# Splitting the first query weights head by head over three engines, in a fused attention and expert kernel

## The edit

Piece 0 of the first weights holds heads 0 to 3. Before, ScalarE copied all four heads in one instruction and VectorE subtracted all four in one. Now ScalarE copies heads 0 and 1 one by one, then the four tiles of turned rows, then heads 2 and 3. VectorE subtracts heads 0 and 1, and GpSimd subtracts heads 2 and 3 ahead of its wait for the rotation tables. The Gelu of the experts' first biases moves from ahead of the copies to step t = 5. No transfer is added or moved in the program. SyncE's load of piece 2 still waits until all four heads of piece 0 have their low half.

```diff
@@ -127,7 +127,7 @@
         block = ctx.enter_context(nc.Block())
 
 
-        FOLD_AT = (-1, 0)
+        FOLD_AT, GELU_AT = (-1, 0), 5
         FA = NP // len(FOLD_AT)
 
         own = range(1, H, 2)
@@ -197,15 +197,15 @@
             for n, to in rotation.items():
                 act.dma_start(to[:], w[n]).then_inc(rotation_loaded, 16)
 
-            act.wait_ge(s["b1_loaded"], 16)
-            act.activation(e_sb["gelu_b1"][:, :], e_sb["b1"][:, 1:CH], ACT.Gelu)
-
             act.wait_ge(wq_loaded[0], 16)
-            act.activation(wq[0][:, 0, :, :], wq_raw[0], ACT.Copy).then_inc(s["wq_high_ready"], HG)
+            for h in range(2):
+                act.activation(head_weights(h, 0), raw_weights(h), ACT.Copy).then_inc(s["wq_high_ready"], 1)
             for i in range(NT):
                 act.wait_ge(s["rows_turned"], i + 1)
                 act.activation(xt[0][:, :, i * P:(i + 1) * P], tile_ps[i][:, 0:D].rearrange("p (c r) -> p c r", c=DC),
                                ACT.Copy).then_inc(s["xt_high_ready"], 1)
+            for h in range(2, HG):
+                act.activation(head_weights(h, 0), raw_weights(h), ACT.Copy).then_inc(s["wq_high_ready"], 1)
 
             def keep_quarter(n):
                 act.wait_ge(s["omap_folded"], n + 1)
@@ -227,6 +227,9 @@
                     act.wait_ge(s["big_done"], h + 1)
                     until(act, s["turned_ready"], h - 1)
                     act.activation(crossed[h % 2][:, :, :, :], big_ps[h % 2][0:QC, :, :].rearrange("p c (b s) -> p c b s", s=S), ACT.Copy).then_inc(s["big_ready"], 1)
+                if t == GELU_AT:
+                    act.wait_ge(s["b1_loaded"], 16)
+                    act.activation(e_sb["gelu_b1"][:, :], e_sb["b1"][:, 1:CH], ACT.Gelu)
                 if t == H - 3:
                     act.activation(first_power[:, :], ident[:, 0:1], ACT.Exp)
                     for n in range(2):
@@ -255,6 +258,10 @@
             pool.wait_ge(s["power_ready"], 1)
             pool.wait_ge(s["eps_added"], 1)
             pool.tensor_tensor(rstd[:, :], moments[:, :, 1], minus_half[:, :], ALU.pow).then_inc(s["rstd_done"], 1)
+            for h in range(2, HG):
+                pool.wait_ge(s["wq_high_ready"], h + 1)
+                pool.wait_ge(s["wq_low_ready"], h)
+                pool.tensor_tensor(head_weights(h, 1), raw_weights(h), head_weights(h, 0).bitcast(F32), ALU.subtract).then_inc(s["wq_low_ready"], 1)
             pool.wait_ge(rotation_loaded, 16 * len(rotation))
 
             def step(t, at):
@@ -370,8 +377,9 @@
                 dve.tensor_scalar(rows[:, i, :], x_sb[:, i, :], moments[:, i, 0:1], rstd[:, i:i + 1], ALU.subtract, ALU.mult).then_inc(s["rows_ready"], 1)
 
 
-            dve.wait_ge(s["wq_high_ready"], HG)
-            dve.tensor_tensor(wq[1][:, 0, :, :], wq_raw[0], wq[0][:, 0, :, :].bitcast(F32), ALU.subtract).then_inc(s["wq_low_ready"], HG)
+            for h in range(2):
+                dve.wait_ge(s["wq_high_ready"], h + 1)
+                dve.tensor_tensor(head_weights(h, 1), raw_weights(h), head_weights(h, 0).bitcast(F32), ALU.subtract).then_inc(s["wq_low_ready"], 1)
             for i in range(NT):
                 dve.wait_ge(s["xt_high_ready"], i + 1)
                 high, low = (half[:, :, i * P:(i + 1) * P] for half in xt)
```

## What the kernel has to compute

```python
# rows: x after a layer norm without weights
q_hk  = (rows @ Wq.T).reshape(B, S, H, K)            # 16 heads of 128
q_big = einsum('bshk,hkq->bshq', q_hk, w_kc_q)       # 192 wide
q_big = q_big * cos_q + rotate_half(q_big) * sin_q
q_r   = einsum('bshq,hqr->bhsr', q_big, W_qr)
...
# experts: rows without a mask meet gelu(gelu(0) @ w1 + b1), which needs gelu(b1) alone
acc = acc + (gelu(gelu(hm) @ w1 + b1) @ w2 + b2)
```

## The kernel as it stood

| what | value |
|---|---|
| time, median of 3 runs | 403.99 us (403.1 to 418.27) |
| the profiled execution's own time | 405.74 us |
| its span on the slowest core (core 7) | 403.9 us |
| spans of the eight cores | 398.7 to 403.9 us |
| PE busy | 371.7 us (92%) |
| DVE busy | 266.1 us (66%) |
| ACT busy | 214.2 us (53%) |
| POOL busy | 194.0 us (48%) |

### Profiler output for the unedited kernel

How to read it: one execution, slowest core, us unless ns; L and a number is a source line. 1 busy time by engine, 2 the same in 40 slices (tenths; PEclk the granted TensorE clock), 3 DMA queues, 4 the chain that set the end, 5 groups by cost and what they waited for, 6 DMA issues and landing times.

```text
span 403.9 us, 8878 instructions; the slowest of 8 cores (398.7 to 403.9 us)
## 1 busy us (share of the span) xinstructions
PE 371.7 (92%) x3158; PEld 292.2 (72%) x3158; DVE 266.1 (66%) x596; ACT 214.2 (53%) x597; POOL 194.0 (48%) x260
## 2 busy tenths in 40 slices
PE   6769999995799999996999999999999998899996
PEld 6536444442677676765887999999999987788995
DVE  3245587775665767652476777777777777877564
ACT  1423435353575665640357566666566665566662
POOL 1055597973238474610176656447445557463000
PEclk9997999999699999999999999999999999999999
DMA  7945210000760000000600060014002100000000
GB/s 198 305 134 206 92 41 2 0 2 0 256 248 2 1 2 2 2 0 0 236 2 2 2 235 2 2 23 170 2 2 95 46 2 2 2 1 2 1 28 27
DMA packets 6587, 23.99 MB, mean 59 GB/s; under 512 B 2192, under 2 KB 3984, under 8 KB 5520
## 3 DMA queue, kind: packets, MB, share of 16 engines
q1 hardware_dynamic: 5744, 23.03, 16.4%
q10 hardware_dynamic: 800, 0.39, 0.4%
HBM read 22.89 MB, written 0.52 MB: 58 GB/s over the span
## 4 chain that ended last, share of the span: by engine, by line
PE 44%; DVE 3%; ACT 2%; issue 2%; POOL 1%; ACTq 0%; DVEq 0%; POOLq 0%
PE s_pair_ps L1154 5%; PE s_vg_ps L71 3%; PE s_vg_ps L70 3%; PE s_vg_ps L72 3%; PE s_head_ps L1040 3%; PE s_s_ps L70 2%; PE s_out_ps L70 2%; PE s_out_ps L1026 2%; PE s_out_ps L71 2%; PE s_out_ps L72 2%; PE s_qk_ps L1086 2%; PE s_pair_ps L1049 2%; PE s_qk_ps L70 2%; PE s_qk_ps L72 2%; PE s_qk_ps L71 2%
## 5 line engine op out<-in xcount | busy, mean ns | idle before, releaser
L1654 DVE RECIPROCAL s_inv_z<-s_s_ps 128x256 f32<-128x256 f32 x16 | 28.1, 1757 | 16.2 <-PE s_s_ps L1238 16.2
L953 POOL TENSOR_TENSOR s_prob_z<-s_prob,s_inv_z 128x256 f32<-128x256 f32 x16 | 11.8, 739 | 49.1 <-ACT s_prob L1367 49.1
L323 PE MATMUL q_big_ps<-q_q_full,staging 128*96 128x512 f32 x64 | 30.9, 605 | 4.6 <-DVE q_straight L407 4.5
L973 POOL TENSOR_TENSOR group_low<-staging,group_high 128x512 fp32r<-128x512 f32 (+1 forms) x18 | 32.9, 1840 | 3.0 <-ACT group_high L1391 3.0
L650 POOL TENSOR_TENSOR a_left_over<-keys,a_weights 128x128 f32<-128x128 f32 x32 | 13.0, 405 | 37.4 <-ACT a_weights L609 37.2
L609 ACT ACTIVATE a_weights<-a_score_ps,a_peak 128x257 f32<-128x257 f32 x64 | 29.9, 482 | 2.0 <-PE a_weight_ps L540 1.1
L407 DVE TENSOR_TENSOR q_straight<-q_big_ps,q_crossed 96x512 f32<-96x512 f32 x32 | 20.5, 680 | 14.1 <-POOL q_crossed L264 13.9
L264 POOL TENSOR_TENSOR q_crossed<-q_crossed,sin_q 96x1024 f32<-96x1024 f32 x8 | 18.8, 2351 | 19.3 <-DMA sin_q<-in_sin_q 15.8
L395 DVE TENSOR_TENSOR q_big_ps<-q_big_ps,cos_q 96x1024 f32<-96x1024 f32 x16 | 19.5, 1222 | 12.4 <-DMA sin_q<-in_sin_q 10.5
L71 PE MATMUL s_vg_ps<-group_high,rows_low 128*128 128x512 f32 x64 | 25.2, 394 | 0.0
L70 PE MATMUL s_vg_ps<-group_low,rows_high 128*128 128x512 f32 x64 | 25.2, 394 | 0.0
(11 more groups left out here) (270 smaller groups left out, 1237.8 us busy)
## 6 DMA issues: line engine op xcount, KB each, us to landing
staging<-in_slot_w SPq DMA_DIRECT2D x4, 2304.0 KB, 10.2
staging<-in_wq SPq DMA_DIRECT2D x4, 512.0 KB, 7.9
fold_w<-in_xwo_t SPq DMA_DIRECT2D x1, 2048.0 KB, 8.4
staging<-in_ffn_a SPq DMA_DIRECT2D x1, 1856.0 KB, 7.5
staging<-in_wkq SPq DMA_DIRECT2D x4, 384.0 KB, 6.2
staging<-in_ffn_b SPq DMA_DIRECT2D x1, 1344.0 KB, 7.5
fold_w<-in_fold SPq DMA_DIRECT2D x1, 1024.0 KB, 12.0
staging<-in_ctx SPq DMA_DIRECT2D x2, 512.0 KB, 15.3
```

The source lines that it names most:

```text
L323: last = pe.matmul(big_ps[h % 2][0:QC, c, :], wkq_raw[k % 2][:, j, c * QC:(c + 1) * QC], q_full[h % 2][:, :], start=True, stop=True)
L973: pool.tensor_tensor(low, part_of(staging[m % 2], part), high.bitcast(F32), ALU.subtract).then_inc(low_ready[part], 1)
L1654: dve.reciprocal(inv_z[u % 2][:, :], s_ps[:, 256:256 + GM]).then_inc(s["inv_z_ready"], 1)
```

## Expected

The prediction saw the first 30 us bound by the rows' low parts, then by sin_q's landing; 1.2 us gained early is lost waiting for the tables and the Gelu is free, so 0 us: 403.9 us, range 402.0 to 405.7 us.

## On the chip

The kernel now needs 0.69% more time.

The change made the kernel 0.7% slower: 406.54 us (median of 6 runs, 405.35 to 407.66) against 404.02 us of the kernel before (median of 6 runs, five of 402.84 to 404.29 us and one of 418.27 us), a ratio of 1.0069 with a 95% interval of 1.0047 to 1.0091. Runs of any kernel in which some cores took about 4% longer than the rest, or that lay over 1.5% above the fastest run of their kernel, are left out of the comparisons. In the two sets of runs taken later beside the experiments the kernel before took 405.0 us both times (8 and 7 runs).

What follows compares the result with a forecast made beforehand.

Steps and rivals of the forecast that it cites:

- The first product starts 1.2 us earlier: At the start, halving VectorE's subtraction (0.6 us) and ScalarE's copies (about the same) moves TensorE's first product to near 12.4 us.
- TensorE's wait for the tables grows from 3.3 to about 4.5 us and takes the gain back: In the first 30 us, TensorE, four heads ahead of VectorE, waits about 4.5 us instead of 3.3 us.
- The tables land near 24.0 us: The rotation tables are requested as before, so sin_q, for which VectorE idles 10.46 us, still lands near 24.0 us.
- Nothing reaches the end, so the sum is 0: Over the whole kernel, the earlier start is lost waiting for the tables and the moved Gelu is free: 0 us.
- A longer rest prolongs the half clock behind it, 406 us: Strongest way to slower: TensorE's rest adds 3 us or so at 1.2 GHz, costing about 1.5 to 2 us.
- The Gelu in step 5 costs nothing: The Gelu with its table load, about 1.5 us, falls into ScalarE's gap of 3.48 us in step 5.
- The bytes ahead of the tables are the same: The loads ahead of the rotation tables carry the same bytes, so sin_q still lands near 24.0 us.

Runs made afterwards that it cites:

- more idle turns: The changed kernel with 24 idle transposes instead of 12 ahead of the first product: 406.82 us, 1.0046 of the kernel before.
- fills in the attention stage: 29 idle transposes in TensorE's waits where the attention stage begins: changed kernel 404.4 us (one usable run), kernel before 401.67 us.

## Review

### Why the prediction was wrong

I predicted 403.9 us, no change, within 402.0 to 405.7 us. Measured: 406.54 us against 404.02 us.

The main cause is late rotation tables on a few cores, and a fall of TensorE's clock behind the wait for them. With the change, TensorE reaches this wait 1.7 us earlier (the third head's product starts at 17.7 us instead of 19.3 us in the mean of eight cores), and the tables' landing varies by over 3 us between cores. On a core where they land late, TensorE now rests 2 to 3.5 us and mostly falls to half clock right behind. Such a core ends 4 to 8 us behind the fastest one, and the slowest core sets the time. With the three context loads moved behind the third piece of weights, so that fewer bytes stand ahead of the tables, the changed kernel took 401.86 us, all its cores within 2.1 us of each other in the profile, and the kernel before with the same move 403.06 us.

A second part comes on top, and no run explains it: the half clock at the start of the attention stage. In the four kernels with the split and without fills there, 7 of 32 profiled cores have it for about 13.7 us, and in the two without the split none of 16. From the first score to the end these seven need 305.8 to 306.2 us, the others 303.5 to 304.8 us. Every profiled core above 404 us had both parts. The slowest core of the kernel before had the first, with about 7 us of half clock at the attention's start, and took 403.9 us. The slowest core after the change, with both, took 405.8 us.

Point by point:

- **The first product starts 1.2 us earlier.** Right in mechanism and nearly in size: 13.4 us instead of 14.4 us in the mean of the cores, 0.95 us.
- **TensorE's wait for the tables grows from 3.3 to about 4.5 us and takes the gain back.** This step failed. In the profile after the change no core waited more than 2.73 us, and what made the kernel slower is how many cores wait 2 us or more and then fall to half clock: two of eight after, one of eight before. I read the slowest core of the profile, core 7, as if it were the kernel. It had a rest of 3.33 us for the tables. Of the other seven cores only two had any noted rest there, of 1.16 and 0.44 us. Four of the seven had fallen to half clock at the first product, after a wait of 2.0 to 2.4 us for the low parts of the rows, and so came late enough for the tables. Core 0 of the kernel before, windows:

```profile
12.00:15.00 3.00, 0.70 (x4) 0.49 (x3) 2.41 (x5) 0.83 (x4) 0.00 (x0) 0.99 0.97 354
15.00:18.00 3.00, 3.00 (x8) 2.32 (x8) 0.00 (x0) 0.60 (x1) 0.00 (x0) 0.50 1.08 398
```

  0.70 us busy in the first three, then a clock of 0.50. The change shortens this wait to 1.1 us or less, and only one core of eight has half clock there, behind an earlier rest of 3.75 us. That is a second gain, which I did not count. It moves most cores to where core 7 was, in front of tables that have not landed.
- **The tables land near 24.0 us.** That was core 7 again. VectorE's wait for them ended at 21.0 to 24.0 us on the eight cores before and at 20.4 to 23.7 us after.
- **Nothing reaches the end, so the sum is 0.** Nearly right for the mean of the cores (400.6 us after, 401.1 and 400.8 us before, from different sets of runs) and wrong for the slowest. In four kernels with the split and the old order of loads (the change, the Gelu put back, more idle turns, fills in the attention stage), 8 of 32 profiled cores have half clock between 24 and 36 us. In three kernels without the split, 1 of 24. In each of the five profiles that have such a core, the slowest core is one of them. Of all timed cores 8 of 48 took 403 us or more after the change, 10 of 120 in the kernel before, and none of 32 after the change with the context later. 404 us or more took 6 of 48 after and 1 of 120 before.
- **A longer rest prolongs the half clock behind it, 406 us.** I named this as the strongest way to a slower time, and its time is close to the measured one by luck. The rest did not grow, and the half clock behind it was no longer on the slowest core after (0.62 from 27 to 36 us) than on the slowest before (0.63). What grew is how many cores come to rest so long and fall, and the half clock at the attention's start. The Trainium skill, in "TensorE: Matmul & The Clock Gate", Part 1, says that the default state of this clock is throttled and that activity releases the throttle. The traces agree: in the changed kernel's core 3 the clock is 1.00 up to the rest of 2.73 us and 0.62 in the nine microseconds behind 27 us.
- **The Gelu in step 5 costs nothing.** Borne out. ScalarE waits 1.97 us behind it, and with the Gelu put back the one run that was profiled took 407.05 us with a like rest (2.58 us) and the same fall. The split does bring 0.3 us with a pause of GpSimd in the middle of the query stage, with or without the Gelu. That term was missing from my sum.
- **The bytes ahead of the tables are the same.** Roughly as I had it: in the mean of the cores sin_q was waited for until 22.3 us before (on three cores a wait for ScalarE ended last) and until 21.7 us after the change. With the 1.5 MB of context requested later it was 20.9 us (on one core a wait for ScalarE ended last). The Trainium skill, "DMA: Bandwidth & Descriptors", on queues, rings and completion order, says that a DMA engine takes turns between the queues that have work, a packet at a time. That fits small tables that share the engines with SyncE's loads and are still waited for until 11.6 to 14.5 us after the request of sin_q, but no run here shows the order of the packets.

The attention stage begins with half clock in all kernels that have no fills there: 7.3 us long in the mean of the cores before, 10.2 us after. With idle transposes there the kernel before gains 0.66%. But the changed kernel with the context later has 9.8 us of it and is fast, so alone it does not bring the loss. Why it is longer with the split is open.

Left open: what decides between a rest with a fall and one without. Of the twelve rests of 2 us or more that TensorE had for the tables in all the profiles, nine had a fall behind them. Those of 2.22, 2.52 and 3.09 us had none, and one of 2.01 us had it.

### What to carry to other kernels

Where the slowest of several cores is the metric, read all cores before summing a gain: a wait that one core shows may be where the others are about to go. Work that starts earlier in front of a transfer that comes no earlier turns into rest, and rest can cost TensorE its clock behind it. So bring the transfer forward together with the work, or leave both: here the same split lost 0.4 to 0.7% alone and gained 0.3% with the loads in another order in both kernels.

### What the runs showed of the hardware

- Half clock falls on cores one by one. The granted clock of a whole span runs from 0.975 to 0.991 within one execution of the change, and the spans from 405.8 to 397.5 us with it.
- An early fall can cost little. Four cores of the kernel before lost time at half clock near 15 us and then found their tables landed. They ended at 399.3 to 400.9 us. Three that had not fallen there and rested little for the tables ended at 398.7 to 400.3 us, and core 7, which had not fallen there and rested 3.33 us, at 403.9 us.
- The same small load lands at very different times: sin_q, waited for until 20.37 to 23.66 us on the eight cores of one execution of the change.
- 29 idle transposes in TensorE's waits at the start of the attention stage kept its clock at 1.00 from 96 to 105 us on all eight cores of the kernel before, to 108 us on seven of them, and gave 0.66%.
